# Two-layer transformer on eight cores: SyncE sends a turn's negated maxima ahead of its requests of experts' weights

**Profiler page.** The page is one execution under the profiler, slowest core; times in us unless marked ns, Lnnn a source line. Parts: engine busy times, 40 slices in busy tenths (PEclk is TensorE's granted clock), DMA queues, the critical chain, the costliest instruction groups (busy, mean ns, idle before and its releaser), DMA issues. The chain is left out here.

```text
span 574.9 us, 8232 instructions; the slowest of 8 cores (563.7 to 574.9 us)
## 1 busy us (share of the span) xinstructions
PE 504.7 (88%) x2660; PEld 340.8 (59%) x2660; DVE 421.2 (73%) x787; ACT 320.0 (56%) x570; POOL 274.4 (48%) x322
## 2 busy tenths in 40 slices
PE   7869999999999889799999998788878878787987
PEld 5625534343444457588888685576555556564976
DVE  2766799967416359778898776879798797888735
ACT  4302345664387677356566455677576666664444
POOL 5001232432157455558999965527438446364010
PEclk9957999997599999899999999999999999899999
DMA  5245350202022384163556312200010003000000
GB/s 121 87 144 108 92 117 16 62 3 76 5 57 84 71 183 131 33 165 124 165 161 169 111 55 59 61 1 14 6 43 14 6 12 84 2 0 1 1 1 10
DMA packets 27926, 38.17 MB, mean 66 GB/s; under 512 B 6466, under 2 KB 17840, under 8 KB 27440
## 3 DMA queue, kind: packets, MB, share of 16 engines
q1 hardware_dynamic: 27052, 36.46, 23.9%
q10 hardware_dynamic: 832, 1.18, 0.8%
HBM read 33.85 MB, written 2.49 MB: 63 GB/s over the span
## 5 line engine op out<-in xcount | busy, mean ns | idle before, releaser
L932 ACT ACTIVATE pt<-psum 128x1024 f32<-128x1024 f32 (+3 forms) x96 | 76.1, 810 | 85.2 <-PE psum L797 84.7
L1043 DVE TENSOR_REDUCE part_max<-psum 128x1 f32<-128x512 f32 (+3 forms) x152 | 90.6, 655 | 25.3 <-PE psum L774 20.3
L127 PEld LDWEIGHTS psum<-ident,centre 128*128 128x128 f32 x450 | 60.7, 205 | 18.3 <-issue 15.9
L771 PE MATMUL psum<-ka,qa 72*128 72x512 bf16 (+3 forms) x192 | 62.2, 376 | 7.9 <-DMA ka<-rows_k 6.8
L127 PE MATMUL psum<-ident,centre 128*128 128x128 f32 x450 | 65.4, 294 | 4.0 <-DVE identb L292 4.0
L991 ACT ACTIVATE va_g<-psum 128x512 f32<-128x512 f32 x66 | 39.4, 599 | 48.9 <-PE psum L871 47.2
L722 POOL TENSOR_SCALAR_AFFINE_SELECT pt<-pt 128x256 f32<-128x256 f32 x64 | 26.3, 414 | 75.3 <-ACT pt L932 74.9
L1441 POOL TENSOR_TENSOR kf<-relu 128x256 f32<-128x256 f32 x52 | 41.9, 828 | 38.2 <-ACT relu L1735 37.7
L797 PE MATMUL psum<-qa,ka 75*128 75x512 bf16 (+3 forms) x192 | 50.0, 344 | 2.0 <-DMA qa<-neg_t 2.0
L869 PE MATMUL psum<-h_hi,moe_hi 128*128 128x512 f32 x116 | 47.5, 409 | 4.6 <-ACT va_g L991 3.4
L771 PEld LDWEIGHTS psum<-ka,qa 72*128 72x128 bf16 x192 | 19.7, 105 | 47.4 <-DVE part_max L1043 32.9
(11 more groups left out here) (311 smaller groups left out, 1187.2 us busy)
## 6 DMA issues: line engine op xcount, KB each, us to landing
qa<-comb_rows SPq DMA_DIRECT2D x64, 256.0 KB, 3.7
moe_raw<-in_moe_w SPq DMA_DIRECT2D x33, 192.0 KB, 2.5
wt_c<-in_channel_w SPq DMA_DIRECT2D x4, 576.0 KB, 3.9
qa<-rows_q SPq DMA_DIRECT2D x9, 192.0 KB
ka<-rows_k SPq DMA_DIRECT2D x9, 192.0 KB
part_od<-acc SPq DMA_DIRECT2D x14, 64.0 KB, 2.1
wmod<-in_L_wmod ACTq DMA_DIRECT2D x2, 384.0 KB, 7.0
rows_q<-part_od SPq DMA_DIRECT2D x2, 384.0 KB, 3.2
```

Source lines behind the costliest of these rows:

```text
L127: pe.matmul(bank[:, 0:P], G.centre[:, :], G.ident[:, :], start=True, stop=True)
L771: mm = pe.matmul(bank[:, nk * h:nk * (h + 1)], qa[0:ROWS, g, h0 + h, chunk(i, P)], ka[0:ROWS, g, h0 + h, k0:k0 + nk], start=True, stop=Tru ...
L932: act.activation(pt[:, u % 4, :, 0:n], score_bank[u % 2][:, :, 0:n], ACT.Exp, scale=SCALE)\
L1043: dve.tensor_reduce(part_max[:, h0:h0 + heads, slot], bank_of("fill", f)[:, 0:heads * nk].rearrange("p (h n) -> p h n", h=heads), AX_X, AL ...
```

**Timings so far.**

| what | value |
|---|---|
| median of 3 runs | 573.3 us (572.78 to 575.19) |
| profiled execution | 576.67 us, span of its slowest core 574.9 us |
| spans of the 8 cores | 563.7 to 574.9 us, core 0 the longest |
| busy share of the span, core 0 | TensorE 88%, DVE 73%, ScalarE 56%, GpSimd 48% |
| TensorE busy, core 0, 110 to 134 us | 24.00 of 24.00 us, granted clock 1.00 |
| TensorE's wait for `qa<-neg_t`, core 0, at 136.17 us | 1.27 us |
| granted clock, 139 to 158 us | core 0 0.52, every other core 1.00 |
| matmuls in 139 to 158 us | core 0 90, core 1 131 |
| copy of turn 3's maxima to `neg_t`, core 0 | 117.34 to 117.56 us |
| copy of turn 4's maxima to `neg_t`, core 0 | 128.74 to 128.96 us |
| P·V products on core 0 around the change | 118.13, 120.79, 122.77 us |
| weight loads, issue to landing, 115 to 140 us | 3.5 us (median of 4) |

**Task.**

```python
def layer0(x, c):                                   # x: (2, 1024, 128) f32, 16 heads of 8
    sa, ca, ga, sb, cb, gb = modulation(silu(c) @ wmod)
    h = layernorm(x) * (1 + ca) + sa
    Q, K, V = heads(h @ WQ.T), heads(h @ WK.T), heads(h @ WV.T)
    scores = where(causal, Q @ K.T / sqrt(8), -1e9)
    e = exp(scores - max(scores, axis=-1))          # the maxima the change is about
    x = x + ga * ((e / sum(e)) @ V) @ WO.T
    h = layernorm(x) * (1 + cb) + sb
    x = x + gb * (shared(h) + routed(h, 64 experts, best 6))   # the experts' weights
    return x
# layer 1: four RWKV layers over 1024 tokens, and 8 experts, best 2
```

**Patch.** In the loop over turns 2 to 5, the four loads that used to follow the pack of each c = 1 block are counted up, and requested only after `neg_rows(n)`. For turn 3 the order was pack 1, loads of experts 4 to 7, pack 2, `neg_rows(3)`; it becomes pack 1, pack 2, `neg_rows(3)`, loads of 4 to 7. For turn 4 it was pack 3, loads of 8 to 11, `neg_rows(4)`; it becomes pack 3, `neg_rows(4)`, loads of 8 to 11. Turns 2 and 5 have no loads of this kind. Nothing else differs.

```diff
                 for n in range(2, NTURN):
                     g, c = TURNS[n]
+                    whole = 0
                     while blocks < BLOCKS.index((g, c or 0)) - 1:
                         pack(blocks)
-                        if BLOCKS[blocks][1] == 1:
-                            cuts = load_experts(cuts + RAWS)
+                        whole += BLOCKS[blocks][1]
                         blocks += 1
                     neg_rows(n)
+                    cuts = load_experts(cuts + RAWS * whole)
                 cuts = load_experts(cuts + 2 + RAWS)
```

**After the run.** The edit cost 1.8% of the run time.

| what | before | changed |
|---|---|---|
| median time of 4 executions each | 573.04 us (569.48 to 575.19) | 583.48 us (582.27 to 594.01) |
| profiled execution | 576.67 us | 582.27 us |
| spans of the 8 cores | 563.7 to 574.9 us | 574.8 to 580.6 us |
| turn 3's copy to turn 4's, by core | 11.40 us | 21.4 to 26.2 us, median 23.2 |
| turn 4's copy to turn 5's, by core | 28.86 us on core 0, 19.6 to 19.9 us on the others | 18.9 to 19.2 us |

The ratio is 1.0183 with a 95% interval of 1.0131 to 1.0236: the kernel is slower. A few executions, of the kernel before and of others, one of 594.01 us here among them, had a disturbed die: the ratios leave them out, the medians and ranges given with them do not.

A forecast was written before the change was run, and what follows sets the result against it. The prediction took always-busy TensorE in layer 0's attention as the bound: 566 us, plus 9 for the wait, plus 8.9 for the lowered clock, less 1 at turn 4, gives 583 us, range 577 to 589.

The forecast's parts named there:

- each of these links: Layer 0 attention: loads of experts 4 to 7 land at about 122.9, GpSimd's mask runs at about 127.9, TensorE idles.
- The wait: At turn 3, TensorE's P·V product of 120.8 waits for two masks, idling about 9.0 us on every core.
- The lowered clock: After the 9 us pause, TensorE runs a slow stretch on all cores, costing about 8.9 us.
- the one slow stretch in the trace of before: Core 0 alone, after its short wait, ran TensorE at 0.52 for some 20 us, costing about 8.9 us.
- the sum I made: Whole kernel: 566 + 9 + 8.9 - 1 = 583 us.
- the median of 566.0 us: Base of the sum: the other die's median core end before the change, against 574.9 for core 0.
- The gain at turn 4: Requests no longer follow 2.00 us of loads, so core 0's 1.27 us wait goes; about 1 us in the sum.
- Core 0's slow stretch of before: Removing core 0's wait at turn 4 saves it the low-clock stretch of about 8.9 us.
- The one way I had named to a time of 572 us: Clock does not fall after the stall, core 0 loses its slow stretch: 573.3 + 9.0 - 8.9 - 1.3 = 572 us.

The follow-up runs named there:

- a second trace: The whole change run once more, nothing else altered, on one chip beside the kernel with 36 filler matmuls: 587.15 us, ratio 1.0253 against the kernel before.

**Why the prediction was right, and which terms were mis-sized.**

**The direction and the mechanism held.** The main cause of the slowdown is a wait of TensorE of 8.5 us on every core. The change puts the requests for the weights of experts 4 to 7 behind a request that waits for turn 3's maxima, so they go out some 20 us later. GpSimd, which cuts those weights and masks scores in one fixed order, waits for them, and TensorE waits for the masks behind the cuts. I predicted each of these links, and the trace shows each (core 4 now, core 0 before): the request at 119.64 instead of 99.01 us, GpSimd idle for 17.44 us ahead of the first cut, the next mask at 127.57 instead of 117.49, TensorE idle for 8.39. With the loads of 4 to 7 alone put back in their place the kernel took 571.65 us; with only them moved it took 586.31. With them requested late but cut later as well, in the block behind those masks, it took 571.78 us, so the late requests cost nothing by themselves. The Trainium skill, in "PSUM — Partial Sum Buffer", section "Engine vs sequencer instructions", says that GpSimd's queue is strictly first in, first out; the trace agrees, with masks whose inputs were ready standing behind the 17.44 us.

**The wait was put at 9.0 us and measured 8.4 to 8.5 on the eight cores of the first trace.** The first load took 2.7 us from its request to the cut (119.64 to 122.35), where I took 3.5 us from the median of four loads before.

**The lowered clock was the term that was mis-sized.** I put it at 8.9 us on every core, the cost of the one slow stretch in the trace of before. From the product with V that ended the pause to the copy of turn 4's maxima, it was 7.95 us on every core before the change, and again 7.95 on every core when 36 extra matmuls filled the pause and the clock stayed at 1.00. With the pause left empty it was 9.5 to 14.3 us. So the lowered clock cost 3.3 us on the median core (3.5 in a second trace), 1.6 at least and 6.4 at most. The clock did fall on every core, as forecast. But it fell in the middle of the pause, so part of the stretch at 0.50 passed while TensorE had nothing to do. On core 4 the clock was at 0.50 from about 123.6 to 144.0 us, about as long as on core 0 before (136.8 to 157.3), but TensorE worked only from 129.44 on. On core 7 it was at 0.50 from about 121.3 to 131.6 only. Why it returned sooner on some cores is open. The Trainium skill, in "TensorE: Matmul & The Clock Gate", section "What's actually happening", says that the clock follows how busy the engine has been and is 1.2 GHz when it is idle; the trace agrees, with 1.00 in 100 to 120 us and 0.50 in 125 to 130.

**That the forecast of 583 us came so close is luck: two errors cancelled.** With the measured terms the sum I made would be 566 + 8.5 + 3.3 - 0.8 = 577 us, at the lower end of my range. The clock was 5.6 us too dear, and three things of 5.8 us together were missing. I added up spans, from the median of 566.0 us, as if they were the program's time. The profiled execution is 1.7 us longer than its longest span (582.27 against 580.6), and the slowest of eight cores ends 1.8 us after their median (580.6 against 578.8). The stretch from turn 5's copy to the end became 2.3 us longer on the median core (416.8 to 419.1 us). The granted clock in 200 to 250 us was 0.93 on four cores, against 0.97 on one and 1.00 on the others before. It was as low there on half the cores even with the pause filled. Why is open.

**The gain at turn 4 was small.** I gave about 1 us on most cores, and the stretch from the copy of turn 4's maxima to that of turn 5's went from 19.6 to 19.9 us on seven cores to 18.9 (19.2 on one). Core 0's slow stretch of before also went, 28.86 to 18.9 us, as forecast; that the removed wait of 1.27 us is what had lowered its clock is not shown. With only the loads at turn 4 moved, the kernel measured 0.3% faster (ratio 0.9968), with an interval, 0.9936 to 0.9999, that only just leaves out no change. The one way I had named to a time of 572 us, that the clock would not fall after the pause, did not happen: it fell on all eight cores.

**What to carry to other kernels.**

When a request is moved behind another in a queue that runs in order, look up what the other one waits for, not only how long its own requests take. Here four loads gave way to requests of 1.82 us, but those waited for an event 18 us later. Then ask who uses the late data, and what stands behind that use in the consumer's own program: a cut that could well have been late held back masks that could not. The same change with the consumer moved along, or made only at the turn where both events are due, showed no loss (571.78 and 571.65 us).

When terms are added up, start from the time that is forecast. A median core's span is not the program's time: here the two differed by 3.5 us (582.27 against 578.8).

**What the runs showed of the hardware that was not expected.**

A pause of TensorE does not cost a fixed amount through the clock. After pauses of 8.4 to 9.3 us at nearly the same place, in three traces of eight cores, the work behind the pause took 1.6 to 6.4 us longer than with the clock held, depending on the core. On one core before the change a wait of 1.27 us was followed by about 20 us at half clock, while waits of 0.6 to 0.9 us on the other seven cores, and two of 1.1 us with only the loads of experts 4 to 7 moved, were followed by none. Plain filler matmuls in an unavoidable pause kept the clock at 1.00 on all eight cores. With 36 of them the program took 3.7 us less than with the pause empty (582.99 against 586.70 us, four executions each with ranges that overlap); 58 instead of 36 overran the pause by some 4 us.
